# Softmax sums produced by the attention matmuls, with the attention output copied out by two engines and shifted by DMA

## What was changed

v is interleaved with ones, so that one matmul of 32 columns gives 16 rows of the output and 16 of the sums, alternating by partition; the matmuls against ones are gone. The 16 matmuls of a task fill both halves of Y1: even heads in the first, odd heads in the second. VectorE copies the whole bank (128x512) into `o_sum`, ScalarE copies it into `att`, and two DMAs move alternate partitions of `att` into `o_sum`, after which each partition of `o_sum` has outputs in one half and sums in the other. The division takes a slot of its own (task n) between d and a, at the end of VectorE's slot; a layer is five slots instead of four, and six samples are in flight instead of five. The row maxima are transposed by VectorE in 32x32 blocks, stored to DRAM and loaded from there into q. TensorE's order in a slot is rearranged, and the modulated copy of layer 0 and the plain copy of layer 1 change engines.

```diff
-SLOTS = STEP * (B - 1) + 15
+PERIOD = 5
+SLOTS = STEP * (B - 1) + 18
...
             def attend(slot, n, l):
                 pe.wait_ge(v_copied[l], n + 1)
-                after_task(pe, mt_copied, last(task_c, slot))
-                after_task(pe, o_ready, last(task_d, slot - 1))
+                after_task(pe, att_copied, last(task_d, slot - 1))
                 for t, done in ((0, exp_a_done), (1, exp_b_done)):
                     pe.wait_ge(done[l], n + 1)
                     for e in range(2):
                         for g in range(G):
-                            nc.tensor.matmul(Y1[32 * g:32 * g + 32, t * P:(t + 1) * P],
-                                             v[l][:, 4 * t + g, 2 * e:2 * e + 2, :], prob[:, g, 2 * t + e, :],
-                                             start=e == 0, stop=e == 1)
-                for e in range(2):
-                    for g in range(G):
-                        last_op = nc.tensor.matmul(Y1[32 * g:32 * g + 32, D:2 * D], ones_of[:, e, :],
-                                                   prob[:, g, e::2, :], start=e == 0, stop=e == 1)
+                            c0 = e * D + t * P
+                            last_op = nc.tensor.matmul(Y1[32 * g:32 * g + 32, c0:c0 + P], flat(v[l][:, 8 * t + 2 * g + e, :, :]),
+                                                       prob[:, g, 2 * t + e, :], start=True, stop=True)
                 last_op.then_inc(att_done[l], 1)
...
+            def attention_copy(slot, n, l):          # ScalarE
+                act.wait_ge(att_done[l], n + 1)
+                before = task_d(slot - 2)
+                if before:
+                    act.wait_ge(o_moved[before[1]], 32 * (before[0] + 1))
+                act.wait_ge(o_copied[l], n + 1)
+                nc.scalar.copy(flat(att[slot % 2][:, :, :]), Y1[:, :]).then_inc(att_copied[l], 1)
...
+            def attention_copy(slot, n, l):          # VectorE
+                dve.wait_ge(att_done[l], n + 1)
+                before = task_d(slot - 2)
+                if before:
+                    dve.wait_ge(o_moved[before[1]], 32 * (before[0] + 1))
+                    dve.wait_ge(o_ready[before[1]], before[0] + 1)
+                nc.vector.tensor_copy(flat(o_sum[slot % 2][:, :, :]), Y1[:, :]).then_inc(o_copied[l], 1)
...
+            def move_attention(slot, n, l):          # DMA
+                src, dst = att[slot % 2], o_sum[slot % 2]
+                sp.wait_ge(att_copied[l], n + 1)
+                sp.dma_start(dst[0:P:2, 1, :], src[1:P:2, 0, :]).then_inc(o_moved[l], 16)
+                sp.dma_start(dst[1:P:2, 0, :], src[0:P:2, 1, :]).then_inc(o_moved[l], 16)
...
             def divide(slot, n, l):
-                dve.wait_ge(att_done[l], n + 1)
-                nc.vector.reciprocal(flat(rsum[:, :, :]), Y1[:, D:2 * D]).then_inc(sum_inverted[l], 1)
+                o_and_sum = o_sum[(slot - 1) % 2]
+                dve.wait_ge(o_moved[l], 32 * (n + 1))
+                dve.wait_ge(att_copied[l], n + 1)
+                nc.vector.reciprocal(flat(rsum[:, :, :]), o_and_sum[:, 1, :]).then_inc(sum_inverted[l], 1)
                 dve.wait_ge(sum_inverted[l], n + 1)
-                after_task(dve, o_proj, task_a(slot - 2))
-                nc.vector.tensor_tensor(flat(oT[slot % 2][:, :, :]), Y1[:, 0:D], flat(rsum[:, :, :]), ALU.mult)\
+                after_task(dve, o_proj, task_a(slot - 1))
+                nc.vector.tensor_tensor(flat(oT[slot % 2][:, :, :]), o_and_sum[:, 0, :], flat(rsum[:, :, :]), ALU.mult)\
                     .then_inc(o_ready[l], 1)
...
-            def max_copy(slot, n, l):
-                dve.wait_ge(mt_done[l], n + 1)
...
-                nc.vector.tensor_copy(nmT[slot % 2][:, :], Y1[0:H, 0:P]).then_inc(mt_copied[l], 1)
+            def transpose_max(slot, n, l):
+                dve.wait_ge(max_done[l], n + 1)
...
+                nc.vector.transpose(nmT[slot % 2][:, :], nm[slot % 2][:, :]).then_inc(mt_ready[l], 1)
...
             for slot in range(SLOTS):                # VectorE
-                if task_a(slot):
-                    divide(slot, *task_a(slot))
+                if task_n(slot):
+                    attention_copy(slot - 1, *task_n(slot))
                 if task_c(slot):
                     row_max(slot, *task_c(slot))
+                    transpose_max(slot, *task_c(slot))
                 if task_a(slot):
                     residual(slot, *task_a(slot))
+                    normalize(slot, *task_a(slot))
                 if task_b(slot):
                     v_copy(slot, *task_b(slot))
...
                 if task_fc2(slot) is not None:
                     finish(task_fc2(slot))
+                if task_n(slot):
+                    divide(slot, *task_n(slot))
...
                 if task_a(slot):                     # TensorE, after scores and project_kq
                     project_out(slot, *task_a(slot))
+                if task_d(slot):
+                    scores_transposed(slot, *task_d(slot))
+                if task_i(slot) is not None:
+                    transpose_inputs(slot, task_i(slot))
                 if task_b(slot):
                     project_v(slot, *task_b(slot))
                 if task_fc1(slot) is not None:
                     fc1(slot, task_fc1(slot), 0)
                 if task_fc2(slot) is not None:
                     fc2(slot, task_fc2(slot), 0)
-                if task_i(slot) is not None:
-                    transpose_inputs(slot, task_i(slot))
-                if task_d(slot):
-                    scores_transposed(slot, *task_d(slot))
-                if task_c(slot):
-                    transpose_max(slot, *task_c(slot))
+                if task_a(slot):
+                    transpose_x(slot, *task_a(slot))
                 if task_i(slot) is not None:
                     transpose_context(slot, task_i(slot))
                 if task_fc1(slot) is not None:
                     fc1(slot, task_fc1(slot), 1)
                 if task_fc2(slot) is not None:
                     fc2(slot, task_fc2(slot), 1)
-                if task_a(slot):
-                    transpose_x(slot, *task_a(slot))
                 if task_d(slot):
                     attend(slot, *task_d(slot))
```

More of the change, by code:

```diff
@@ L49 @@
 NMOD = 16
-C_ID, C_ONES = 0, 128
-NCONST = C_ONES + 64
+NCONST = P
 def layered(first, slot):
     for l in range(LAYERS):
-        n, off = divmod(slot - first - 4 * l, STEP)
+        n, off = divmod(slot - first - PERIOD * l, STEP)
         if off == 0 and 0 <= n < B:
@@ L82, in task_d, with task_n @@
     return layered(3, slot)
+def task_n(slot):
+    return layered(4, slot)
 def task_a(slot):
-    return layered(4, slot)
+    return layered(5, slot)
 def task_fc1(slot):
-    return single(13, slot)
+    return single(16, slot)
 def task_fc2(slot):
-    return single(14, slot)
+    return single(17, slot)
 def last(task, slot):
@@ L151, in build @@
         crT = ring(4, "crT", [P, KT, P])
-        xb = ring(5, "xb", [P, D])
-        gate = ring(4, "gate", [P, 4, D])
+        xb = ring(6, "xb", [P, D])
+        gate = ring(5, "gate", [P, 4, D])
         y = ring(2, "y", [P, D])
@@ L168, in build @@
         k32 = ring(2, "k32", [P, KT, P])
-        nm = ring(2, "nm", [P, H])
-        nmT = ring(2, "nmT", [H, P])
+        nm = ring(2, "nm", [P, 32])
+        nmT = ring(2, "nmT", [P, 32])
+        att = ring(2, "att", [P, 2, KT * P])
+        o_sum = ring(2, "o_sum", [P, 2, KT * P])
         oT = ring(2, "oT", [P, KT, P])
@@ L220, in build @@
         xc_loaded = sems("xc_loaded", 2)
-        gate_loaded = sems("gate_loaded", 4)
+        gate_loaded = sems("gate_loaded", 5)
         y_stored = sems("y_stored", 2)
@@ L237, in build @@
         att_done = sems("att_done", 3)
+        att_copied = sems("att_copied", 3)
+        o_copied = sems("o_copied", 3)
         sum_inverted = sems("sum_inverted", 3)
@@ L253, in build @@
         k_ones = sems("k_ones", 3)
+        o_moved = sems("o_moved", 3)
+        m_stored = sems("m_stored", 3)
         m_padded = sems("m_padded", 3)
+        max_dram = [nc.dram_tensor(f"max_scratch{j}", (P, 32), F32, kind="Internal").ap() for j in range(2)]
         gates_dram = nc.dram_tensor("gates_scratch", (B, 4 * D), F32, kind="Internal").ap()
@@ L275, in build @@
         ALL_SET = GATES_READY + 2
-        TABLES = 3 + 1 + LAYERS + NMOD
+        TABLES = 3 + 1 + LAYERS + 2 + NMOD
         def after(eng, sem_, x):
@@ L325, in pad_k, with pad_ones, store_max @@
                 sp.dma_start(dst[0:P - HD, 1:C4:2, :].bitcast(F32), src[HD:P, :, :]).then_inc(k_padded[l], 16)
+            def pad_ones(n, l):
                 sp.wait_ge(k_padded[l], 32 * (n + 1))
-                sp.dma_start(dst[HD:P:32, :, :].bitcast(F32), ones_row[:, :, :]).then_inc(k_ones[l], 16)
+                sp.dma_start(kp[l][HD:P:32, :, :].bitcast(F32), ones_row[:, :, :]).then_inc(k_ones[l], 16)
+            def store_max(slot, n, l):
+                sp.wait_ge(mt_ready[l], n + 1)
```

(83 more changed lines are left out.)

29 lines of the change are left out of this document (13 added, 16 removed).

## The computation

```python
x = x + attend(ada_ln(x, cond) @ Wq + bq, ada_ln(ctx, cond) @ Wkv + bkv) @ Wp + bp    # layer 0: cross
x = x + g_sa * (attend(qkv of ln(x) * (1 + sc_sa) + sh_sa) @ sa_proj_w + sa_proj_b)   # layer 1: self
x = x + (attend(q of ln(x), k and v of ctx) @ ca_proj_w + ca_proj_b)                  # layer 2: cross
h = gelu((ln(x) * (1 + sc_ff) + sh_ff) @ fc1_w + fc1_b)
x = x + g_ff * (h @ fc2_w + fc2_b)
# attend: per head softmax(q @ k.T / 4) @ v
```

## Where the time went without the edit

| what | value |
|---|---|
| time, median of 3 executions | 2175.32 us (2173.83 to 2175.4) |
| the profiled execution's own time | 2175.67 us |
| its span in the profile | 2173.5 us |
| busy: PE, DVE, ACT, POOL | 2069.3, 1481.9, 1070.5, 350.3 us |
| chain that ended last, by engine | PE 89%, ACT 4%, issue 3%, DVE 3%, DMA 1% |
| granted TensorE clock, mean | 0.982 |
| VectorE, one multiply of 128x256 out of PSUM (oT L541; tmp_y L607 the same) | 425 ns |
| VectorE, one residual add, its bn_stats, bn_aggr and variance add (L571, L573, L575, L577) | 415, 428, 182, 159 ns |
| ScalarE, one input copy with scale and shift (cT L420; xT alike) | 479 ns |

### Profiler output for the unedited kernel

How to read it: one execution, slowest core, us unless ns; L and a number is a source line. 1 busy time by engine, 2 the same in 40 slices (tenths; PEclk the granted TensorE clock), 3 DMA queues, 4 the chain that set the end, 5 groups by cost and what they waited for, 6 DMA issues and landing times.

```text
span 2173.5 us, 67362 instructions
## 1 busy us (share of the span) xinstructions
PE 2069.3 (95%) x27146; PEld 1725.7 (79%) x27146; DVE 1481.9 (68%) x2648; ACT 1070.5 (49%) x2305; POOL 350.3 (16%) x587
## 2 busy tenths in 40 slices
PE   4689999999999999999999999999999999999987
PEld 3578888888888888888888888888888888888875
DVE  1377777777777777776777777777677777777652
ACT  0235545555554554555555555455555555545533
POOL 0111111111111111111111111111111111111100
PEclk9699999999999999999999999999999999999998
DMA  5222222222223223222222322322222222232210
GB/s 191 65 82 78 75 83 78 71 82 78 80 73 87 77 75 84 78 70 83 78 71 83 85 77 76 85 78 71 83 78 73 80 85 77 74 87 78 61 45 18
DMA packets 247442, 170.12 MB, mean 78 GB/s; under 512 B 20704, under 2 KB 236960, under 8 KB 247008
## 3 DMA queue, kind: packets, MB, share of 16 engines
q1 hardware_dynamic: 247136, 165.81, 27.0%
HBM read 59.56 MB, written 8.65 MB: 31 GB/s over the span
## 4 chain that ended last, share of the span: by engine, by line
PE 89%; ACT 4%; issue 3%; DVE 3%; DMA 1%; SPq 0%; POOL 0%; ACTq 0%; DVEq 0%; POOLq 0%
PE ps_y L705 17%; PE ps_y L793 11%; PE ps_y L803 10%; PE ps_x L732 10%; PE ps_y L772 8%; PE ps_y L720 8%; PE ps_y L777 8%; PE ps_y L713 7%; PE ps_x L690 5%; ACT prob L467 3%; PE ps_y L761 1%; PE ps_y L747 1%; PE ps_y L739 1%; DVE rsum L538 1%; PE ps_x L649 1%
## 5 line engine op out<-in xcount | busy, mean ns | idle before, releaser
L467 ACT ACTIVATE prob<-ps_x 128x1024 f32<-128x1024 f32 x384 | 372.3, 1021 | 534.4 <-PE ps_x L732 534.4
L538 DVE RECIPROCAL rsum<-ps_y 128x256 f32<-128x256 f32 x192 | 337.5, 1758 | 331.8 <-PE ps_y L777 331.8
L547 DVE TENSOR_REDUCE nm<-ps_x 128x16 f32<-128x2048 f32 x192 | 438.3, 2283 | 14.1 <-PE ps_x L690 14.1
L459 ACT ACTIVATE q<-ps_y,cols 128x128 f32<-128x128 f32 x384 | 120.0, 363 | 474.8 <-PE ps_y L705 474.8
L393 POOL TENSOR_TENSOR rstd<-ve,eps_pow 128x1 f32<-128x1 f32 x192 | 104.3, 543 | 1444.8 <-DVE ve L577 1444.8
L793 PE MATMUL ps_y<-mlpT,w_fc 128*128 128x128 f32 x2048 | 256.6, 280 | 0.9 <-ACT mlpT L420 0.9
L793 PEld LDWEIGHTS ps_y<-mlpT,w_fc 128*128 128x128 f32 x2048 | 250.9, 197 | 4.8 <-ACT mlpT L420 1.3
L803 PE MATMUL ps_y<-w_fc,hT 128*128 128x256 f32 x1024 | 243.3, 381 | 2.5 <-ACT hT L476 2.5
L772 PE MATMUL ps_y<-prob,v 128*32 128x128 f32 x6144 | 222.5, 278 | 11.0 <-ACT prob L467 2.5
L732 PE MATMUL ps_x<-qp,kp 17*128 17x128 f32 x6144 | 227.8, 285 | 4.5 <-DMA qp<-nmT 1.8
L732 PEld LDWEIGHTS ps_x<-qp,kp 17*128 17x128 f32 x6144 | 193.0, 188 | 45.9 <-issue 38.6
(11 more groups left out here) (78 smaller groups left out, 2607.4 us busy)
## 6 DMA issues: line engine op xcount, KB each, us to landing
gate<-gates_scratch SPq DMA_DIRECT2D x64, 512.0 KB, 3.9
qp<-q SPq DMA_DIRECT2D x192, 128.0 KB, 2.3
kp<-k SPq DMA_DIRECT2D x192, 128.0 KB, 2.3
qp<-q SPq DMA_DIRECT2D x192, 112.0 KB, 2.4
kp<-k SPq DMA_DIRECT2D x192, 112.0 KB, 2.4
qp<-nmT SPq DMA_DIRECT2D x768, 2.0 KB
x_in<-in_x SPq DMA_DIRECT2D x64, 128.0 KB, 2.1
c_in<-in_ctx SPq DMA_DIRECT2D x64, 128.0 KB, 2.2
```

Source lines behind the costliest of these rows:

```text
L467: nc.scalar.activation(prob[:, :, 2 * t:2 * t + 2, :], x_of[:, :, 2 * t:2 * t + 2, :], ACT.Exp, scale=SCALE).then_inc(done[l], 1)
L538: nc.vector.reciprocal(flat(rsum[:, :, :]), Y1[:, D:2 * D]).then_inc(sum_inverted[l], 1)
L547: nc.vector.tensor_reduce(nm[slot % 2][:, :].rearrange("p (c g) -> p g c", g=G), x_of, AX.X, ALU.max, negate=True).then_inc(max_done[l], 1)
```

## On the chip

The edit cost 7.1% of the run time.

The changed kernel takes 2328.87 us (median of 4, 2324.8 to 2334.87) against 2174.57 us: a ratio of 1.0712, 95% interval 1.0682 to 1.0742. It is 154 us slower.

A forecast was written before the change was run, and what follows sets the result against it. TensorE's work was taken as the bound (89% of the chain, 31.97 us a period). Saving 4.3 us, less 1.7 and 0.9, nets 1.7 a period, 64 times about 109; 2175 - 109 + 15 = 2081 us, predicted 2080 (2010 to 2140).

The forecast's parts named there:

- The work taken off TensorE: On TensorE: matmuls against ones, 0.86 us in every slot, and transposed maxima, 0.21 us in two slots, saving 3.0 us a period.
- The wait for the exponentials: In slot i: the chain runs through ScalarE's exponentials; moving the transposed scores ahead covers 1.3 us of that wait.
- VectorE's lateness in slot i: VectorE enters slot i about 2.1 us late, so the transposed scores wait for the maximum: 1.7 us a period lost.
- The step that failed: In slot i: the sum had no term for the new DMAs; two DMAs appeared only in the slower case.
- 0.9 us for ScalarE's input copies: In the fc1 slot: the four input copies end after TensorE wants them, losing 0.9 us.
- full clock: Across the kernel: durations taken from the earlier trace, with no term for a slower TensorE clock.
- The way to slower that the forecast named: VectorE, ahead of ScalarE's copy and two DMAs, holds TensorE 1.7 us in every slot: about 2300 us; chance of slower 0.09.
- The 15 us that the forecast gave to three more slots of filling and draining: At the run's start and end: three more slots, partly empty, cost about 15 us.

## Looking back

### Why the prediction was wrong

The forecast was 2080 us, faster by 95; measured were 2329 us, slower by 154.

**The main cause.** The change is right about TensorE's work, and loses more than that by the order of two queues that run strictly in order, in one slot of three, the short one in which a new input is transposed. SyncE's queue got three more DMA issues (two moves of 0.54 and 0.60 us, a store of 0.38 us), the moves at its head, behind a wait for ScalarE's copy; so the padding of q and k (the DMAs that copy them into padded buffers), which the next slot's scores need, was issued 6.3 us into the slot instead of 3.3. And VectorE finished a sample before it divided, so the maximum came late. With the three issues given to ScalarE's queue alone the kernel took 2175.2 us, 154 us less; with VectorE's two steps exchanged alone 2259.43 us, 69 less; with both 2038.28 us, 291 less and 6% faster than the kernel before. The queue is the larger part, and the exchange is worth 69 us while the queue is full and 137 us once it is free: one wait hides behind the other.

**Where the 157 us between the two spans lie.** Call the kernel with both put right (the three issues on ScalarE's queue, the division first) the reordered one; it runs the same 23,882 matmuls as the changed kernel, so their busy times can be compared. Removed work: TensorE was busy for 2069.3 us before and for 1894.4 us in the reordered kernel, -174.9 (at a mean clock of 0.982 and 0.969, so not the removed work alone). The same matmuls took 2018.4 us in the changed kernel at a mean clock of 0.911 against 0.969: +124.0. Idle time: +208.3. The sum is +157.4 us.

**The work taken off TensorE: right. The wait for the exponentials: counted, but not there.** The forecast took 0.86 us in every slot for the matmuls against ones and 0.21 us in two of three for the transposed maxima off the path, 3.0 us a period, and added 1.3 us for a wait for ScalarE's exponentials in slot i, which the new order would cover: 4.3 us. In the reordered kernel a period takes 28.96 us instead of 31.97, that is 3.01 us less, about the removed work. Of the 1.3 us there was little to gain. The chain of the kernel before does run through the exponentials in slot i, but TensorE had other matmuls to do meanwhile: it was idle for 0.42 us of the 9.50 us of such a slot, and it waited for exponentials for 2.5 us in the whole run (0.3 us in the reordered kernel). That the chain leaves an engine does not say that the engine stands still.

**VectorE's lateness in slot i: right in mechanism and size.** The forecast gave 1.7 us a period; measured were 103.1 us in 67 waits, none above 1.8 us, 1.6 us a period. In one slot i followed in the trace the transposed scores began 5.2 us into the slot; the forecast had the maximum ready at 5.1. Exchanging the two steps brought the wait to 4.3 us in all.

**The step that failed: that nothing else in slot i would be late.** The forecast followed VectorE, ScalarE and TensorE through the slot, but of the new DMAs it named only the moves, as part of a danger, and none of them had a term in the sum. The term that it did have behind the slot, 0.9 us for ScalarE's input copies, was mis-sized: TensorE waited 1.5 + 0.9 = 2.4 us in the whole run for them, and 2.7 us in the reordered kernel, where no late padding hides them. In its place stood the padding, 123.2 us of waiting, 1.9 us a period. That it is the place in SyncE's order and not the amount of data is shown twice. With the two moves alone issued by ScalarE, the same bytes, the kernel took 2212.44 us and the scores waited 66.9 us; these moves then also have a DMA queue of their own, but with the padding at the head of SyncE's queue, and all DMAs still in it, the scores waited 16.2 us. That order did not help the kernel (2490.67 us): it made the store of the maxima and their load late instead, 183.7 us.

**The second step that failed: full clock.** Every duration was taken from a trace in which the clock was granted at 1.00 but for the start and the end. With waits of 1.64, 0.30 and 2.28 us in one slot i, the clock went to 0.50 for some 6 us, and the projections of q and k took 3.71 us instead of 1.98. With TensorE's waits filled by matmuls that nobody reads, the clock rose to 0.96 and the time fell by 63 us although 196 us of work were added. The Trainium skill, "TensorE: Matmul & The Clock Gate", section "What's actually happening", says that a gate sets the clock by how busy TensorE has been recently, so that the default is the lower rate and activity releases it; the trace agrees, with 0.50 granted from 1042 to 1048 us, behind the idle stretch, and 1.00 again from 1050 us on. So each microsecond of waiting cost more than itself: between the reordered and the changed kernel, which run the same matmuls, lie 171.5 us of idle time and 124.0 us of slower matmuls.

**The way to slower that the forecast named came near in time, not in kind.** It said 2300 us if TensorE were held by 1.7 us in every slot. It is held so once a period; the rest is the padding and the clock.

**What stays open.** How much of the padding's delay comes from being issued late and how much from slow landing was not separated by a run. In one slot i of the changed kernel the padding's first DMA took 3.56 us to land while the DMA engines were 99% busy, just after the gate's 512 KB had been issued; the order of the queue puts that load 0.94 us ahead of the padding, and 2.4 us ahead in the reordered kernel. No run changed the gate's place alone. The median from issue to landing speaks for the late issue: for one of the two paddings of q (112 KB) it is 2.4 us before, 3.1 us in the changed kernel, and 3.3 us in the reordered one, which waits far less. The 15 us that the forecast gave to three more slots of filling and draining were not measured apart.

### What to carry to other kernels

Count DMA issues as work of the engine that issues them, with their durations from the trace, and follow that queue through the shortest stage in order, waits included, just as you would VectorE: a transfer that nobody waited for can become the last one to arrive because something was put in front of it. When a change adds issues, look first at what stands behind them, and give them to an engine that sits idle at that moment; here ScalarE, idle until the projections were done. And when TensorE may fall idle, add the price of its lower clock to the price of the wait.

### What the runs showed of the hardware that was not expected

- A DMA issue kept SyncE's queue for 0.34 to 0.69 us in most cases and sometimes for over 1 us (a padding at 1072.24 us took 1.60 us), and this does not follow the bytes: the 16 KB store of the maxima took 0.38 us, the 512 KB gate load 0.37 us, the 64 KB moves 0.54 and 0.60 us. ScalarE's queue took 0.33, 0.47 and 0.62 us for the store and the two moves. The Trainium skill, "DMA: Bandwidth & Descriptors", section "Issuing engines are not separate DMA queues", says that starting DMAs from several engines only saves the sequencer's time to start them, which it calls usually small beside the transfer. Here it was not small: a move kept the queue for 0.54 or 0.60 us and landed 1.9 us after its issue (median), the three new issues together took 1.52 us of a slot of some 12 us, and with them on ScalarE's queue the kernel was 154 us of 2329 faster. The time to start them need not be the whole saving, since the moves also made SyncE's queue wait for ScalarE's copy; no run separates the two.
- The half clock outlived the wait: after 2.28 us of idle time up to 1042.42 us, the clock stood at 0.50 from 1042 to 1048 us, while TensorE worked without a break from 1042.42 us on.
- The same reciprocal of 128x256 took 1743 ns from SBUF and 1758 ns from PSUM; a copy of 128x512 out of PSUM took 686 ns on VectorE and 586 ns on ScalarE.
